# Second attention: value matmuls on split weights and values, three passes of 64-row tiles

## The diff under test

The transposed weights are written as a high part PTh (fp32r, ScalarE) and a low part PTl (VectorE, a new operation `turned_low`, PSUM minus PTh). The values get vh (ScalarE, one copy of 128x1024 a group) and vl (GpSimd, one subtraction a group). `attend(t)` makes three passes, vl by PTh, vh by PTl and vh by PTh, the two halves alternating, and waits for the low part. The values of the next group are loaded earlier, and qT lies in a buffer of the stage before.

```diff
@@ -1075,17 +1075,18 @@
                 .then_inc(self.s["wq_lo"], 1)
 
 
-def layer_1_attention(nc, a, x_all, gates, ident, xTh, xTl, att, experts):
+def layer_1_attention(nc, a, x_all, gates, ident, xTh, xTl, ffn, att, experts):
     with ExitStack() as ctx:
         al = Pool(nc, ctx, "g")
         cosq, sinq, cap, wqh, wql = att.cosq, att.sinq, att.cap, att.wqh, att.wql
         wo_land, kT, vr = att.wo_land, att.kT, att.vr
         woh, wol = al.sb("woh", [P, GH, D], F32R), al.sb("wol", [P, GH, D], F32R)
-        qT = al.sb("qT", [P, BATCH, GH, SEQ])
+        qT = ffn.lora[:].rearrange("p c (b h q) -> p (c b) h q", h=GH, q=SEQ)
         qcos, qsw = al.sb("qcos", [P, 2, D]), al.sb("qsw", [P, 2, D])
         S = al.sb("S", [P, PAIRS, 2, P])
         smax, ssum, srec = (al.sb(n, [P, PAIRS, 4]) for n in ("smax", "ssum", "srec"))
-        PT = al.sb("PT", [P, PAIRS, 2 * P])
+        PTh, PTl = al.sb("PTh", [P, PAIRS, 2 * P], F32R), al.sb("PTl", [P, PAIRS, 2 * P], F32R)
+        vh, vl = al.sb("vh", [P, PAIRS, DK], F32R), al.sb("vl", [P, PAIRS, DK], F32R)
         oh, ol = al.sb("oh", [P, 2, GH, 2, SEQ], F32R), al.sb("ol", [P, 2, GH, 2, SEQ], F32R)
 
         a_ps = att.a_ps
@@ -1094,7 +1095,7 @@
         s = {n: al.sem(n) for n in (
             "cap0", "wo_hi", "wo_lo",
             "qsw", "qcos", "qsin", "qrot", "score", "cap", "mx", "sub", "expd", "ssum", "srec", "norm",
-            "t", "pt", "av", "ohi", "olo", "wo", "x")}
+            "t", "pt", "pt_lo", "v_hi", "v_lo", "av", "ohi", "olo", "wo", "x")}
         s.update(att.s)
 
         xt_ps, m_ps = al.ps("xt_ps", [P, KT, P]), al.ps("m_ps", [P, MID + EXPERTS])
@@ -1130,10 +1131,10 @@
                     att.load_wq(sp, a, g + 2)
                 sp.wait_ge(s["score"], CH * g + CH)
                 att.load_k(sp, g + 1)
+                sp.wait_ge(s["v_lo"], g + 1)
+                att.load_v(sp, g + 1)
                 sp.wait_ge(s["wo_lo"], GH * g + GH)
                 att.load_wo(sp, a, g + 1)
-                sp.wait_ge(s["av"], PAIRS * g + PAIRS)
-                att.load_v(sp, g + 1)
 
             group(0)
             with sp.Fori(1, GROUPS - 2) as g:
@@ -1170,8 +1171,11 @@
 
                 def transposed(t):
                     act.wait_ge(s["t"], PAIRS * g + t + 1)
-                    act.activation(PT[:, t], s_ps[t % 2][:, 0:2 * P], ACT.Copy).then_inc(s["pt"], 1)
-
+                    act.activation(PTh[:, t], s_ps[t % 2][:, 0:2 * P], ACT.Copy).then_inc(s["pt"], 1)
+
+                act.wait_ge(s["v_in"], 16 * g + 16)
+                after(act, s["av"], PAIRS * g)
+                act.activation(vh[:], vr[:], ACT.Copy).then_inc(s["v_hi"], 1)
                 exp(g, 0)
                 exp(g, 1)
                 exp(g, 2)
@@ -1240,6 +1244,8 @@
                         .then_inc(s["wo_lo"], 1)
 
             def group(g, q=True, wq=True):
+                pool.wait_ge(s["v_hi"], g + 1)
+                pool.tensor_tensor(vl[:], vr[:], vh[:].bitcast(F32), ALU.subtract).then_inc(s["v_lo"], 1)
                 if q:
                     if late(g):
                         wo_low(g, woh, wol)
@@ -1327,6 +1333,11 @@
                     dve.reciprocal(stat(srec, c), stat(ssum, c)).then_inc(s["srec"], 1)
                     dve.wait_ge(s["srec"], CH * g + c + 1)
                     dve.tensor_tensor(chunk(c), chunk(c), rows(srec, c), ALU.mult).then_inc(s["norm"], 1)
+
+                def turned_low(t):
+                    dve.wait_ge(s["pt"], PAIRS * g + t + 1)
+                    dve.tensor_tensor(PTl[:, t], s_ps[t % 2][:, 0:2 * P], PTh[:, t].bitcast(F32), ALU.subtract)\
+                       .then_inc(s["pt_lo"], 1)
 
                 def out_low(t):
                     for b in range(2):
@@ -1355,6 +1366,8 @@
                 if late(g):
                     add(g - 1, PAIRS - 1)
                 if not q:
+                    turned_low(0)
+                    turned_low(1)
                     out_low(0)
                 if not late(g):
                     cosine(g + 1, 0)
@@ -1363,6 +1376,9 @@
                 if not q:
                     out_low(1)
                 for i in range(AHEAD):
+                    if q and i == AHEAD - 1:
+                        turned_low(0)
+                        turned_low(1)
                     if q and (i or late(g)):
                         cosine(g + 1, i)
                     if i == 0:
@@ -1372,6 +1388,8 @@
                 for t in range(PAIRS):
                     if q or t > 1:
                         out_low(t)
+                    if t + 2 < PAIRS:
+                        turned_low(t + 2)
                     if q and t + AHEAD <= QT:
                         rotate(g + 1, t + AHEAD - 1)
                     if q and t + AHEAD < QT:
@@ -1436,7 +1454,7 @@
                     if c % 2 == 0:
                         pe.wait_ge(s["qrot"], QT * g + GH * (1 + c // 2))
                     if c < 2:
-                        after(pe, s["pt"], PAIRS * g)
+                        after(pe, s["pt_lo"], PAIRS * g)
                     else:
                         pe.wait_ge(s["cap"], CH * g + c - 1)
                     for t in range(2):
@@ -1450,12 +1468,13 @@
                                                      start=True, stop=True)
                     last.then_inc(s["score"], 1)
                 def attend(t):
-                    pe.wait_ge(s["pt"], PAIRS * g + t + 1)
+                    pe.wait_ge(s["pt_lo"], PAIRS * g + t + 1)
                     after(pe, s["olo"], 2 * (PAIRS * g + t))
-                    for b in range(2):
-                        r = slice(b * SEQ, b * SEQ + SEQ)
-                        last = pe.matmul(o_ps[b][:].rearrange("p h q -> p (h q)"), vr[r, t, :], PT[r, t, :],
-                                         start=True, stop=True)
+                    for n, (w, m) in enumerate(((vl, PTh), (vh, PTl), (vh, PTh))):
+                        for b in range(2):
+                            r = slice(b * SEQ, b * SEQ + SEQ)
+                            last = pe.matmul(o_ps[b][:].rearrange("p h q -> p (h q)"), w[r, t, :], m[r, t, :],
+                                             start=(n == 0), stop=(n == 2))
                     last.then_inc(s["av"], 1)
 
                 parts = (wqh, wql) if not q else (woh, wol)
@@ -1472,7 +1491,7 @@
                 def transpose(t):
                     pe.wait_ge(s["norm"], CH * g + t // 2 + 1)
                     if t >= 2:
-                        pe.wait_ge(s["pt"], PAIRS * g + t - 1)
+                        pe.wait_ge(s["pt_lo"], PAIRS * g + t - 1)
                     for h in range(2):
                         last = pe.transpose(s_ps[t % 2][:, h * P:h * P + P], S[:, t, h], ident[:])
                     last.then_inc(s["t"], 1)
@@ -1488,7 +1507,7 @@
                 transpose(1)
                 if q:
                     project_q(g + 1, AHEAD - 1)
-                pe.wait_ge(s["v_in"], 16 * g + 16)
+                pe.wait_ge(s["v_lo"], g + 1)
                 for t in range(PAIRS):
                     attend(t)
                     if t + 2 < PAIRS:
@@ -1644,7 +1663,7 @@
         att = AttentionInputs(al, k_dram, v_dram)
         layer_0_ffn(nc, a, x_all, ident, gates, xTh, xTl, ffn, att)
         experts = Experts(Pool(nc, ctx, "exp"))
-        layer_1_attention(nc, a, x_all, gates, ident, xTh, xTl, att, experts)
+        layer_1_attention(nc, a, x_all, gates, ident, xTh, xTl, ffn, att, experts)
         layer_1_ffn(nc, a, x_all, ident, gates, experts, out)
 
 
```

## The program it belongs to

```python
q = rope(x @ wq)                       # 32 heads of 128
k = rope(ctx @ wk); v = ctx @ wv       # 8 heads of 128
qg = q.reshape(bs, N_KV_HEADS, g, s, D_K)
scores = jnp.einsum('bhgqd,bhkd->bhgqk', qg, k) / scale
masked = jnp.where(mask[:, None, None].astype(bool), scores, -1000000000.0)
w = jax.nn.softmax(masked, axis=-1)
out = jnp.einsum('bhgqk,bhkd->bhgqd', w, v)
return out.transpose(...).reshape(...) @ wo
```

## Baseline

| what | value |
|---|---|
| time before, median of 3 | 868.49 us (866.21 to 869.62) |
| profiled execution, its own time | 871.38 us |
| its span | 869.4 us |
| granted TensorE clock, mean | 0.963 |
| TensorE matmul busy | 785.9 us (90%) |
| VectorE busy | 601.7 us (69%) |
| ScalarE busy | 368.2 us (42%) |
| GpSimd busy | 278.8 us (32%) |
| subtraction PSUM minus SBUF, 128x256, VectorE L1334, mean of 128 | 418 ns |
| GpSimd multiplication, 128x512, L1233, mean of 64 | 1290 ns |
| GpSimd low part of wo, four of 128x512, in the third group | 567.64 us, for 5.94 us |
| ScalarE high part of wo, four of 128x512, in the third group | 566.95 us, for 2.18 us |
| ScalarE's last copy of the group before | 556.76 us, for 0.66 us (2 ops) |
| the next group's GpSimd low part of wo starts | 627.10 us |

### Its profile

One profiled execution on the slowest core, in us unless ns is written; L12 is line 12 of the kernel. 1 busy time (PEld: TensorE's weight loads), 2 busy tenths in 40 slices (PEclk: granted clock), 3 DMA queues, 4 the chain that ended last, 5 costly groups with the idle time before them and its releaser, 6 DMA issues. The chain is left out here.

```text
span 869.4 us, 16451 instructions
## 1 busy us (share of the span) xinstructions
PE 785.9 (90%) x6160; PEld 582.0 (67%) x6160; DVE 601.7 (69%) x984; ACT 368.2 (42%) x718; POOL 278.8 (32%) x230
## 2 busy tenths in 40 slices
PE   4788898898889889878999999999999999999995
PEld 2566676676667445666777767767767777677683
DVE  4977978988885376487486494684764855946866
ACT  4546465555644422235434343352344333433321
POOL 3524304412420331345343342252343423422010
PEclk9979999999999999899999999999999999999997
DMA  7350221112001901021031030210210300200002
GB/s 267 92 168 25 61 61 48 48 48 72 24 26 49 237 9 49 19 68 54 1 102 46 24 121 0 96 49 0 96 48 0 113 32 24 72 0 25 1 1 98
DMA packets 35410, 51.64 MB, mean 59 GB/s; under 512 B 5675, under 2 KB 17963, under 8 KB 35379
## 3 DMA queue, kind: packets, MB, share of 16 engines
q1 hardware_dynamic: 35235, 50.93, 17.9%
q10 hardware_dynamic: 144, 0.29, 0.1%
HBM read 40.73 MB, written 10.49 MB: 59 GB/s over the span
## 5 line engine op out<-in xcount | busy, mean ns | idle before, releaser
L1233 POOL TENSOR_TENSOR g_qsw<-g_qsw,att_sinq 128x512 f32<-128x512 f32 x64 | 82.3, 1290 | 193.0 <-ACT g_qsw L1151 193.0
L87 PE MATMUL att_a_ps<-att_xTh,att_wql 128*128 128x512 f32 x256 | 108.1, 422 | 16.3 <-DVE g_qcos L1282 11.7
L1151 ACT ACTIVATE g_qsw<-att_a_ps 64x512 f32<-64x512 f32 x128 | 75.7, 592 | 100.4 <-PE att_a_ps L87 83.2
L1282 DVE TENSOR_TENSOR g_qcos<-att_a_ps,att_cosq 128x512 f32<-128x512 f32 x64 | 44.1, 690 | 89.1 <-ACT g_qsw L1151 89.0
L87 PE MATMUL att_a_ps<-att_xTl,att_wqh 128*128 128x512 f32 x256 | 101.8, 398 | 0.0
L87 PE MATMUL att_a_ps<-att_xTh,att_wqh 128*128 128x512 f32 x256 | 101.7, 397 | 0.0
L87 PE MATMUL att_a_ps<-g_woh,g_ol 128*128 128x512 f32 x224 | 90.6, 404 | 0.0
L87 PE MATMUL att_a_ps<-g_woh,g_oh 128*128 128x512 f32 x224 | 88.8, 396 | 0.0
L87 PE MATMUL att_a_ps<-g_wol,g_oh 128*128 128x512 f32 x224 | 88.3, 394 | 0.0
L1169 ACT ACTIVATE g_oh<-g_o_ps 128x256 fp32r<-128x256 f32 x128 | 42.1, 381 | 98.7 <-PE g_o_ps L1457 98.3
L1340 DVE SCALAR_TENSOR_TENSOR all_x_all<-att_a_ps,all_small,all_x_all 128x512 f32<-128x512 f32 x64 | 47.9, 749 | 51.7 <-PE att_a_ps L87 51.6
(11 more groups left out here) (185 smaller groups left out, 1672.6 us busy)
## 6 DMA issues: line engine op xcount, KB each, us to landing
att_wq_land<-in_wq SPq DMA_DIRECT2D x8, 1024.0 KB, 6.9
att_wo_land<-in_wo SPq DMA_DIRECT2D x8, 1024.0 KB, 5.4
k_scratch<-a_krot SPq DMA_DIRECT2D x8, 512.0 KB, 2.6
v_scratch<-a_vrow SPq DMA_DIRECT2D x8, 512.0 KB, 3.6
att_kT<-k_scratch SPq DMA_DIRECT2D x8, 512.0 KB, 4.9
att_vr<-v_scratch SPq DMA_DIRECT2D x8, 512.0 KB, 3.4
a_ctx_t<-in_ctx SPq DMA_DIRECT2D x8, 256.0 KB, 3.7
a_land<-in_wk SPq DMA_DIRECT2D x8, 256.0 KB, 3.8
```

The source lines that it names most:

```text
L87: last = pe.matmul(out, w, m, start=(k == 0 and n == 0), stop=(k == k_steps - 1 and n == 2))
L1151: act.activation(qsw[h:h + 64, i % 2], bank("q", i, first)[64 - h:128 - h, :], ACT.Copy)\
L1233: pool.tensor_tensor(t, t, sinq[:].rearrange("p (o q) -> p o q", o=1).broadcast_to([P, D // SEQ, SEQ]), ALU.mult).then_inc(s["qsin"], 1)
L1282: dve.tensor_tensor(qcos[:, i % 2].rearrange(per_seq, q=SEQ), bank("q", i, first)[:].rearrange(per_seq, q=SEQ), cosq[:].rearrange("p (o q) ...
```

## Expected

TensorE was taken to pace most of a group, VectorE the stretch from scores to third query projection. Plus 1.8, plus 0.9, minus 1.6 us gave plus 8 us over seven groups; with the last group, plus 6: 874 us (864 to 886).

## Timing with the edit

New time over old: 1.0216, so slower.

The changed kernel takes 886.88 us (median of 4, 883.5 to 888.45) against 867.45 us before (median of 4, 866.21 to 869.62): a ratio of 1.0216, interval 1.0187 to 1.0245, so slower, by an amount that may lie on either side of 2%. The profiled execution took 883.5 us.

What follows compares the result with a forecast made beforehand.

Steps and rivals of the forecast that it cites:

- The wait in a middle group: Before attend(0), in each of seven groups with a next projection: TensorE loses 1.8 us until the first low part is ready.
- The gain of the three passes: Each attend, from its start to the transposes behind it: 0.63 us becomes about 0.42 us, saving 1.6 us a group.
- The three slots: Within an attend: six 256-column matmuls of about 0.115 us, halves overlapping in pairs, come to 0.35 us.
- the little that was added to them: Within an attend: the step from 0.35 us for three overlapped slots to the expected 0.42 us or so.
- The first group: Counted as one of seven groups with the same sum, about plus 1.1 us each, plus 8 us together.
- The last group: Group without a next projection: saves 1.6 us on TensorE and pays some VectorE time, given no size.
- The collision of GpSimd and VectorE: GpSimd's value subtraction over VectorE's subtraction of the maxima: another 0.9 us a group, going straight to attend(0).

## Review

### Why the prediction was wrong

The prediction was 874 us (864 to 886); the kernel takes 886.88 us. The direction and the wait in a middle group were right, the size was not. The prediction added 6 us: a wait of 1.8 us in each of seven groups, 0.9 us in each for a collision of GpSimd and VectorE, and 1.6 us saved in each of eight groups. Measured are 19.4 us (19.0 us in the profiles). The term most mis-sized is the saving (5 us in place of 13 us); next come the first and the last group, which it took for groups like the others or left at nothing.

**Main cause of the slowdown: low parts of the softmax weights that VectorE makes too late in its order.** They stand behind a rotation, a cosine and another rotation, so the first value matmul of a group waits for them. With only the first two of each of the first seven groups moved ahead of the first rotation, all work kept, the kernel took 875.34 us in place of 886.88 us: 11.5 us of the 19.4 us. With the low parts of the softmax weights left out altogether it took 870.13 us, and with the low part of the values left out too 860.25 us, under the 867.5 us of the kernel before.

**The wait in a middle group: right.** Predicted 1.8 us, measured 1.71 to 1.76 us in the six groups after the first.

**The gain of the three passes: mis-sized.** Predicted 0.2 us for each value multiplication, measured 0.08 us (0.63 us to 0.55 us), so 5 us over 64 in place of 13 us. The three slots came out as predicted, with the halves overlapping: 0.115 us expected, 0.12 us measured. What failed is the little that was added to them, 0.07 us: with six passes in place of three the same multiplication took 0.91 us, 0.36 us more, so 0.19 us of the 0.55 us are paid once for each multiplication. The Trainium skill says in "TensorE: Matmul & The Clock Gate", section "Part 3: Packing small matmuls — row/col tiling", that matmuls on different row groups of the array run at the same time. The trace agrees: even with all passes of one half placed before those of the other, one of each half starts at 602.26 us, and the multiplication takes 0.56 us.

**The first group: the step that took it for one like the others.** The prediction multiplied one group's sum by seven. In the first group TensorE waited 4.44 us, where it had waited 0.70 us before, and GpSimd's subtraction stretched one of VectorE's operations from 0.69 us to 2.71 us. That group alone cost 5.7 us, all of it ahead of its first value matmul (3.7 us of the wait and 2.0 us of the stretched operation), against the 1.1 us allowed for it.

**The last group: a term put at nothing.** Seven times 1.1 us less the 1.6 us saved in the last group is the whole of the 6 us; the VectorE time that the prediction named there got no size. In the last group VectorE makes the first low part behind a normalisation and an addition to x, and TensorE stood 3.07 us ahead of the first value matmul, where it had stood 0.30 us: 2.8 us. Where the first two low parts of the other seven groups were moved ahead, this wait stayed (3.08 us); where the low parts of the weights were left out, it was 0.81 us.

**The time behind the middle groups.** From the low part of wo in the seventh group to the end it grew by 4.9 us, and with the low parts of the weights left out it was 5.6 us shorter than with them. It is made up of the seventh group's wait (1.8 us, one of the predicted seven), the last group's (2.8 us) and about 1.5 us for the clock in the seventh group, less what the shorter multiplications saved.

**The collision of GpSimd and VectorE: right in kind, too large for a middle group.** Predicted 0.9 us on VectorE's operation, measured 0.5 us (1.20 us against 0.69 us), and 2.0 us in the first group. It was to go straight to the first value matmul; in a middle group it met TensorE sooner, at the wait for VectorE's addition to x (4.9 us in five waits, 2.1 us before). Without that subtraction on GpSimd, and with the wait for the low weights kept, a group without a fall of the clock took 60.61 us in place of 61.14 us, and the kernel 882.81 us, 4.1 us less, which is not clear of the scatter of the runs. The Trainium skill says in the "GPSIMD Engine Reference", section "8. Key points", that GpSimd shares its SBUF interfaces with VectorE and that VectorE's instructions with two SBUF inputs contend with it. The trace agrees for those: 0.69 us alone, up to 2.71 us under the GpSimd subtraction. Both times VectorE's operation ended 0.55 us behind GpSimd's (381.79 against 381.24 us in the first group, 563.16 against 562.61 us in a middle one); it took longer in the first group because it began 0.2 us into GpSimd's 2.36 us, in the middle one 1.7 us into 2.37 us. VectorE's new subtraction, which has one input in PSUM, kept within 411 to 418 ns in all 64.

**The clock: not in the sum.** From the first scores on, the granted clock was 0.91 in the first group (0.95 before) and 0.92 behind the middle groups (0.94 before). In the seventh group one fall can be priced: behind its wait the granted clock was 0.77 from 763 to 769 us, and from 767.03 to 769.16 us matmuls of 512 columns started 0.43 us apart in place of 0.23 us, the lower of the clock's two levels (1.2 and 2.4 GHz). From its first value matmul to its eighth this group took 38.40 us in place of 37.41 us, though seven multiplications were 0.08 us shorter, so the fall cost about 1.5 us. In the kernel without the low values, the groups in which the clock fell at the new wait took 62.2 us, those in which it did not 60.6 us. What the clock cost in the first group was not separated.

The sum as it should have stood, an estimate from these rows: waits of 3.7 us in the first group, 1.75 us in each of the next six and 2.8 us in the last, 17.0 us; collisions of 2.0 us and six times 0.5 us; 1.5 us for the clock; less 64 times 0.08 us: 18.4 us. By stretches the profiles show 5.7 us in the first group, 8.4 us in the five middle ones and 4.9 us behind them, 19.0 us.

### What to carry to other kernels

A new small operation is priced by its place in its engine's order, not by its length: 0.42 us of VectorE work held TensorE for 1.76 us, and moving two such operations in each of seven groups (14 of 64) gave back 11.5 us. A group's sum is not to be multiplied over the first and the last group without reading their rows, and where the saving is a few short matmuls, the fixed part of the burst (here 0.19 of 0.55 us) has to be in the estimate.

### What was not expected of the hardware

The two 64-row halves overlap whatever their order: 0.55 us when they alternate and 0.56 us when one follows the other in the program. A wait of 1.76 us on TensorE is followed by a fall of the granted clock in some groups and not in others of the same run (0.79 and 1.00 in the 6 us around it, in the kernel without the low part of the values); a group in which it falls takes 1.6 us longer.
